# Scaling softmax exponentials by their inverse sums before the transposes, in a fused attention and mixture-of-experts kernel

## The edit

The 16 blocks of exponentials are divided by their sums on VectorE, in two halves (`divide`), before TensorE transposes them. The route of the inverse sums (`inverse_sums`, `transpose_sums`, `keep_l`) goes. The values product writes its columns in another order, so that two 128 x 256 operations with a mask of one column combine it. The values product stands after half of the third expert block instead of ahead of it. ScalarE takes over the copy of the old values (`move_halo`) and the upper part of x (`x_hi`) from VectorE.

```diff
 # ScalarE
-            def keep_l(t):
-                act.wait_ge(s["l_ps"], t + 1)
-                copy(lT[:, :], S[:, 0, :]).then_inc(s["l_kept"], 1)
+            def move_halo(t):
+                copy(v0[0:WIN, :], v1[WIN:P, :]).then_inc(s["halo_moved"], 1)
+
+            def x_hi(t):
+                act.wait_ge(s["xT_ps"], t + 1)
+                act.wait_ge(s["v_ps"], t)
+                copy(xTh[:, :, :].rearrange("p c k -> p (c k)"), FM[:, 0:D]).then_inc(s["xTh_ready"], 1)
...
                 attention_hi(i)
-                if ahead:
+                if ahead >= 1:
+                    move_halo(i + 1)
                     gelu(i + 1, 2)
                     keep_q(i + 1)
+                if ahead >= 2:
+                    x_hi(i + 2)
+                if ahead >= 1:
                     gelu(i + 1, 3)
 # VectorE
+            def x_lo(t):
+                dve.wait_ge(s["xTh_ready"], t - 1)
+                V.tensor_tensor(xTl[:, :, :].rearrange("p c k -> p (c k)"), FM[:, 0:D],
+                                f32(xTh[:, :, :].rearrange("p c k -> p (c k)")), ALU.subtract).then_inc(s["xT_ready"], 1)
...
-            def inverse_sums(t):
-                dve.wait_ge(s["exp_done"], t * 2 + 2)
-                step(V.reciprocal(rl[:, :], lsum[:, :]), cur[0])
-                for eo in range(2):
-                    q = slice(eo * WIN, (eo + 1) * WIN)
-                    V.tensor_copy(rlw[q, :, :, eo, :], rl[q, :].rearrange("p (j a) -> p a j", j=HP).unsqueeze(3).to_broadcast([WIN, 4, HP, DH])
-                                  ).then_inc(s["rlw_ready"], 1)
+            def divide(t, half):
+                dve.wait_ge(s["exp_done"], t * 2 + half + 1)
+                n = slice(half * NU // 2, (half + 1) * NU // 2)
+                step(V.reciprocal(rl[:, n], lsum[:, n]), cur[0])
+                ex = e_sb[:, half * NP // 2:(half + 1) * NP // 2, :, :].rearrange("p u a k -> p (u a) k")
+                V.tensor_tensor(ex, ex, rl[:, n].unsqueeze(2).to_broadcast([P, NU // 2, WIN]), ALU.mult).then_inc(s["e_scaled"], 1)
...
             def attention_rows(t):
                 dve.wait_ge(s["pv_ps"], t + 1)
-                dve.wait_ge(s["l_kept"], t + 1)
-                step(V.tensor_tensor(lT[:, :].rearrange("p (a c) -> p a c", a=2), S[:, 2:4, 0:D],
-                                     lT[:, :].rearrange("p (a c) -> p a c", a=2), ALU.mult), cur[0])
-                pv4 = lT[:, :].rearrange("p (a g e q) -> p g a e q", a=2, g=DC, e=2)
-                V.tensor_tensor(at[:, :].rearrange("p (g a q) -> p g a q", g=DC, a=2),
-                                pv4[:, :, :, 0, :], pv4[:, :, :, 1, :], ALU.add).then_inc(s["at_ready"], 1)
+                pv = S[:, 2:4, 0:D].rearrange("p a (e r) -> p a e r", e=2)
+                rows = at[:, :].rearrange("p (a r) -> p a r", a=2)
+                step(V.tensor_scalar(rows, pv[:, :, 0, :], owner[:, 0:1], None, ALU.mult), cur[0])
+                V.scalar_tensor_tensor(rows, pv[:, :, 1, :], owner[:, 1:2], rows, ALU.mult, ALU.add).then_inc(s["at_ready"], 1)
...
+                divide(i, 0)
                 expert_evicted(i)
+                divide(i, 1)
                 weights_low(i)
-                inverse_sums(i)
                 weights_high(i)
...
 # TensorE
             def transpose_exp(t, half):
-                pe.wait_ge(s["exp_done"], t * 2 + half + 1)
+                pe.wait_ge(s["e_scaled"], t * 2 + half + 1)
...
                 transpose_exp(i, 1)
                 if ahead >= 1:
-                    hidden(i + 1, 1, 0, HIDDEN // 2)
-                transpose_sums(i)
-                if ahead >= 1:
-                    hidden(i + 1, 1, HIDDEN // 2, HIDDEN)
+                    hidden(i + 1, 1)
+                    hidden(i + 1, 2, 0, HIDDEN // 2)
                 values_product(i)
                 if ahead >= 1:
-                    hidden(i + 1, 2)
+                    hidden(i + 1, 2, HIDDEN // 2, HIDDEN)
                 if ahead >= 2:
                     pe.wait_ge(s["y_evicted"], i + 2)
                     transpose_x(i + 2)
                 if ahead >= 1:
-                    pe.wait_ge(s["l_kept"], i + 1)
                     transpose_qk(i + 1)
                 project_out(i)
```

More of the change, by code:

```diff
@@ L110, in attention_and_experts @@
         warm = sb("warm", [P, 1])
-        rlw = sb("rlw", [P, 4, HP, 2, DH])
         aTh, aTl = sb("aTh", [P, DC, P], F32R), sb("aTl", [P, DC, P], F32R)
@@ L200, in attention_and_experts @@
             gap_ready gap_exp wtop_ready xs_ready xT_ps xT_ready qk_ps qk_biased sq_ready ss_ready qw_ready
-            qkn_ready v_ps v_ready qkT_ps khalo_ready q_kept k_kept s_ps merged max_ready
-            exp_done pT_ps pT_low pT_high rlw_ready l_ps l_kept pv_ps at_ready aTh_ready aT_ready o_ps acc_done xres_loaded
+            qkn_ready v_ps halo_moved xTh_ready v_ready qkT_ps khalo_ready q_kept k_kept s_ps merged max_ready
+            exp_done pT_ps pT_low pT_high e_scaled pv_ps at_ready aTh_ready aT_ready o_ps acc_done xres_loaded
             xres_ready xg_loaded gT_ps gTh_ready gT_ready h_ps h_evicted h_split y_ps y_evicted y_stored
@@ L564, in exponentials, with turn @@
                     jj, ag = u // 4, u % 4
+                    of = (jj * DC + ag % DC) * 2 + ag // DC
                     ex = nc.scalar.activation(e_sb[:, jj * DC + ag % DC, ag // DC, :], S[:, jj, ag * P:ag * P + WIN], ACT.Exp,
-                                              bias=nmax[:, u:u + 1], accum_out=lsum[:, u:u + 1])
+                                              bias=nmax[:, u:u + 1], accum_out=lsum[:, of:of + 1])
                     if u % (NU // 2) == NU // 2 - 1:
                         ex.then_inc(s["exp_done"], 1)
-            def keep_l(t):
-                act.wait_ge(s["l_ps"], t + 1)
-                copy(lT[:, :], S[:, 0, :]).then_inc(s["l_kept"], 1)
+            def move_halo(t):
[4 more added lines that the diff above has]
+                copy(xTh[:, :, :].rearrange("p c k -> p (c k)"), FM[:, 0:D]).then_inc(s["xTh_ready"], 1)
             def attention_hi(t):
                 act.wait_ge(s["at_ready"], t + 1)
-                copy(aTh[:, :, :].rearrange("p c t -> p (c t)"), at[:, :]).then_inc(s["aTh_ready"], 1)
-            def turn(e, i, last, ahead=1):
+                copy(aTh[:, :, :].rearrange("p c (a q) -> p c a q", a=2), at[:, :].rearrange("p (a c q) -> p c a q", a=2, c=DC)).then_inc(s["aTh_ready"], 1)
+            def turn(e, i, last, ahead=2):
                 if last:
@@ L587, in turn @@
                     gelu(i + 1, 0)
-                keep_l(i)
                 if ahead:
@@ L604, in _ @@
                 turn(e, e * UE + (UE - 1), True)
-            with act.Fori(NT - UE, NT - 1) as i:
+            with act.Fori(NT - UE, NT - 2) as i:
                 turn(NE - 1, i, False)
+            turn(NE - 1, NT - 2, False, ahead=1)
             turn(NE - 1, NT - 1, False, ahead=0)
@@ L629, in _ @@
             V.memset(kT[:, :, :], 0.0)
-            V.memset(rlw[:, :, :, :, :], 0.0)
             def statistics(g):
@@ L720, in values @@
                 bv_b = qkv_bias[:, 2 * D:3 * D]
-                step(V.tensor_copy(v0[0:WIN, :], v1[WIN:P, :]), cur[0])
+                if isinstance(t, int) and t == 0:
+                    step(V.tensor_copy(v0[0:WIN, :], v1[WIN:P, :]), cur[0])
+                else:
+                    dve.wait_ge(s["halo_moved"], t)
                 dve.wait_ge(s["v_ps"], t + 1)
@@ L807, in _ @@
             base += steps[0]
-            PER = 1 + 1 + 1 + 1
+            PER = 1 + 1 + 1
             blocks = S[:, :, :].rearrange("p j (u k) -> p (j u) k", k=P)
@@ L849, in attention_rows @@
                 dve.wait_ge(s["pv_ps"], t + 1)
-                dve.wait_ge(s["l_kept"], t + 1)
-                step(V.tensor_tensor(lT[:, :].rearrange("p (a c) -> p a c", a=2), S[:, 2:4, 0:D],
-                                     lT[:, :].rearrange("p (a c) -> p a c", a=2), ALU.mult), cur[0])
-                pv4 = lT[:, :].rearrange("p (a g e q) -> p g a e q", a=2, g=DC, e=2)
-                V.tensor_tensor(at[:, :].rearrange("p (g a q) -> p g a q", g=DC, a=2),
-                                pv4[:, :, :, 0, :], pv4[:, :, :, 1, :], ALU.add).then_inc(s["at_ready"], 1)
+                pv = S[:, 2:4, 0:D].rearrange("p a (e r) -> p a e r", e=2)
+                rows = at[:, :].rearrange("p (a r) -> p a r", a=2)
+                step(V.tensor_scalar(rows, pv[:, :, 0, :], owner[:, 0:1], None, ALU.mult), cur[0])
+                V.scalar_tensor_tensor(rows, pv[:, :, 1, :], owner[:, 1:2], rows, ALU.mult, ALU.add).then_inc(s["at_ready"], 1)
             def attention_lo(t):
                 dve.wait_ge(s["aTh_ready"], t + 1)
-                V.tensor_tensor(aTl[:, :, :].rearrange("p c t -> p (c t)"), at[:, :],
-                                f32(aTh[:, :, :].rearrange("p c t -> p (c t)")), ALU.subtract).then_inc(s["aT_ready"], 1)
```

(9 more changed lines are left out.)

## The program it belongs to

```python
x = x + _L0_attn_ref(layernorm(x), ...) + _L0_ffn_ref(layernorm(x), ...)
# attention, for each head
scores = jnp.where(invalid, neg_inf, einsum('bhqd,bhkd->bhqk', rms(q), rms(k)) / sqrt(D))
...
attn = jax.nn.softmax(scores, axis=-1)
out = jnp.einsum('bhqk,bhkd->bhqd', attn, v)
return out.transpose(0, 2, 1, 3).reshape(B, T, E) @ wo + bo
# experts, in 8 chunks of the routed rows
h = gelu(chunks @ W1)        # 256 -> 1024
eo = h @ W2                  # 1024 -> 256
```

## The kernel as it stood

| what | us |
|---|---|
| median of three runs (lowest, highest) | 1480.43 (1477.64, 1482.52) |
| the profiled execution: its own time / span of its trace | 1478.82 / 1477.0 |
| TensorE busy in the stretch from 700 to 880 us | 174.13 of 180.00 |
| VectorE / ScalarE / GpSimd busy in the same stretch | 139.21 / 130.99 / 130.80 |
| combining the values product, mean (L851, L854) | 0.692, 0.457 |
| reciprocal of 16 sums, mean (L838) | 0.244 |
| split of a 128 x 512 block in SBUF, mean (L739) | 0.716 |

### One profiled run, no edit

How to read it: one execution, slowest core, us unless ns; L and a number is a source line. 1 busy time by engine, 2 the same in 40 slices (tenths; PEclk the granted TensorE clock), 3 DMA queues, 4 the chain that set the end, 5 groups by cost and what they waited for, 6 DMA issues and landing times.

```text
span 1477.0 us, 42876 instructions
## 1 busy us (share of the span) xinstructions
PE 1311.0 (89%) x15407; PEld 1220.0 (83%) x15408; DVE 1135.2 (77%) x2075; ACT 995.7 (67%) x3191; POOL 969.2 (66%) x925
## 2 busy tenths in 40 slices
PE   5747999999999999999999999999999999999910
PEld 5737999889998999898988999899989998899800
DVE  7695777877787777877787778877787777877778
ACT  4655777677776777776776777677777778677600
POOL 6307777777777777776777776777777777776500
PEclk8978999999999999999999999999999999999955
DMA  9601111111021011111110012111111012011099
GB/s 301 227 1 61 30 36 64 58 36 36 28 89 36 30 34 64 53 36 36 60 60 32 28 36 88 32 36 36 60 57 36 32 60 64 26 36 36 23 323 366
DMA packets 68557, 102.66 MB, mean 70 GB/s; under 512 B 7593, under 2 KB 50097, under 8 KB 68529
## 3 DMA queue, kind: packets, MB, share of 16 engines
q1 hardware_dynamic: 47536, 60.33, 12.0%
q0 software_dynamic: 12288, 33.57, 7.3%
q10 hardware_dynamic: 8704, 8.39, 1.6%
HBM read 68.71 MB, written 33.55 MB: 69 GB/s over the span
## 4 chain that ended last, share of the span: by engine, by line
PE 62%; DVE 16%; issue 10%; DMA 4%; POOL 3%; ACT 3%; DVEq 1%; SPq 1%; POOLq 0%; ACTq 0%
PE ffn_ps L1098 18%; PE hidden_ps L1046 17%; PE attn_ps L946 10%; PE scores_ps L1126 4%; PE scores_ps L1105 3%; DVE hl L739 3%; DMA out_dram<-raw 3%; ACT scratch L565 3%; PE scores_ps L1038 2%; PE scores_ps L1113 2%; DVE v L724 2%; PE hidden_ps L1032 1%; DVE xTl L697 1%; DVE scratch L766 1%; DVE xTh L696 1%
## 5 line engine op out<-in xcount | busy, mean ns | idle before, releaser
L400 POOL TENSOR_TENSOR rms<-rms,minus_half 128x32 f32<-128x32 f32 x64 | 349.4, 5460 | 5.3
L565 ACT ACTIVATE scratch<-scores_ps,nmax 128x64 f32<-128x64 f32 x1024 | 303.8, 350 | 66.7 <-DVE nmax L819 66.6
L1046 PE MATMUL hidden_ps<-gTh,w1h 128*128 128x256 f32 x1024 | 309.7, 302 | 1.5 <-issue 1.5
L1098 PE MATMUL ffn_ps<-w2h,hh 128*128 128x256 f32 x1024 | 289.7, 283 | 1.6 <-DVE w2l L733 1.6
L1046 PE MATMUL hidden_ps<-gTl,w1h 128*128 128x256 f32 x1024 | 287.1, 280 | 0.0
L1046 PE MATMUL hidden_ps<-gTh,w1l 128*128 128x256 f32 x1024 | 286.6, 280 | 0.0
L1098 PE MATMUL ffn_ps<-w2h,hl 128*128 128x256 f32 x1024 | 284.0, 277 | 0.0
L1098 PE MATMUL ffn_ps<-w2l,hh 128*128 128x256 f32 x1024 | 283.9, 277 | 0.0
L565 ACT ACTIVATION_READ_ACCUMULATOR scratch<-scores_ps,nmax 128x1 f32 x1024 | 249.6, 244 | 0.0
L541 ACT ACTIVATE hf<-hidden_ps 128x512 f32<-128x512 f32 x256 | 153.0, 598 | 130.0 <-PE hidden_ps L1046 123.4
L1046 PEld LDWEIGHTS hidden_ps<-gTh,w1h 128*128 128x128 f32 x1024 | 193.5, 189 | 14.4 <-issue 14.4
(11 more groups left out here) (179 smaller groups left out, 3003.3 us busy)
## 6 DMA issues: line engine op xcount, KB each, us to landing
raw<-in_L_ffn_W_dram SPq DMA_DIRECT2D x32, 512.0 KB, 4.0
xn_all<-in_L_attn_x_dram SPq DMA_DIRECT2D x16, 512.0 KB, 8.9
normed_rows<-xn_all SPq DMA_DIRECT2D x16, 512.0 KB, 7.2
xres<-in_L_attn_x_dram SPq DMA_DIRECT2D x64, 128.0 KB, 2.1
side<-expert_rows SPq DMA_DIRECT2D x16, 512.0 KB, 5.7
out_dram<-raw ACTq DMA_DIRECT2D x32, 256.0 KB, 6.0
hf<-expert_rows SPq DMA_DIRECT2D x8, 512.0 KB, 5.7
xy<-expert_rows SPq DMA_DIRECT2D x8, 512.0 KB, 5.7
```

The source lines that it names most:

```text
L400: step(nc.gpsimd.tensor_tensor(rms[:, :], rms[:, :], minus_half[:, :].to_broadcast([P, 2 * H]), ALU.pow), base)
L565: ex = nc.scalar.activation(e_sb[:, jj * DC + ag % DC, ag // DC, :], S[:, jj, ag * P:ag * P + WIN], ACT.Exp, bias=nmax[:, u:u + 1], accum_ ...
L1046: return MM(HB[:, q % 2, (f % 2) * UNIT:(f % 2 + 1) * UNIT], (w1h, w1l, w1h)[k][:, c, f * P:(f + 1) * P], (gTh, gTh, gTl)[k][:, c, :], sta ...
L1098: last = MM(FM[:, n * D:(n + 1) * D], h[:, c, rows], w[:, c, :], start=(c == 0 and k == 0), stop=(c == FCH - 1 and k == 2))
```

## Forecast, written ahead of the run

TensorE was taken to bound the turns; 0.82 us saved against new waits of 0.2 and 0.45 us gave -0.17 us a turn, 11 us over 64 turns, less 1 to 2 us given back: 1471 us, between 1450 and 1490.

## On the chip

Change in run time: +0.39%.

The changed kernel takes 1486.32 us (median; 1485.08 to 1490.11), the kernel before 1481.51 us over the same comparison. The ratio is 1.0039, with a 95% interval of 1.0023 to 1.0055: slower by 0.4%, where 11 us of gain had been forecast.

A forecast was written before the change was run, and what follows sets the result against it.

The forecast's parts named there:

- The wait ahead of the q and k projection: TensorE's 0.38 us wait for the lower part of x on VectorE, forecast to go as VectorE loses some 0.7 us.
- The transposes of the sums: Four transposes of the inverse sums, removed from TensorE's list, forecast to save 0.44 us a turn.
- The wait for the second half of the division: New TensorE wait before the second transposes: divided exponentials ready near 804.4, TensorE there near 804.2, about 0.2 us.
- The wait for the output projection: New TensorE wait of about 0.45 us: 0.70 us less cover after the values product, way about 0.25 us shorter.
- The cover of 0.70 us: Half an expert block that no longer covers the way from values product to output projection, 0.70 us less cover.
- this way had no slack: Before the output projection: the lower part ended at 810.10 and the projection began right then.
- The two operations that combine the product: Two 256-wide operations of 0.42 us in place of 0.69 and 0.46, making the way about 0.25 us shorter.
- The first half of the exponentials: Ahead of the first transposes: ends at 800.99 and is divided by about 802.1, just in time.
- These two kinds of turn: The 7 turns that also load weights, where exponentials already come late, were to give back about 1 to 2 us.
- the sum: Saving and two new waits per turn: -0.82 + 0.2 + 0.45 = -0.17 us, 11 us over 64 turns.
- The way named for the other side: Both divisions 0.4 us later than reckoned every turn, between other VectorE work, ending near 1490 us; slower overall given 0.23.

## Afterwards

### Why the prediction was wrong

The main cause of the slowdown: TensorE saves 0.92 us in an ordinary turn, that is one that neither loads weights nor follows one that does (0.43 and 0.45 as below, and 0.04 ahead of the first transposes of the exponentials), and loses 1.01 us to waits that are new or longer (0.48 and 0.53 as below). The division now stands between the exponentials and their transposes, and the values product was put so late that what the output projection needs is not ready. With only the two copies moved to ScalarE the old kernel took 1451.24 us, 30 us less. The division in place of the transposed sums, with the new way of combining the product, took 14 of these back (1465.64 us with both), and the later values product another 21 (1486.32 us). The prediction forecast 1471 us and had the sign wrong.

- The wait ahead of the q and k projection, for the lower part of x, was to go: 0.38 us. Right. It went wholly, and the way from the scores to that projection got 0.43 us shorter.
- The transposes of the sums were to save 0.44 us. Right: the way from the second transposes to the values product went from 2.39 to 2.71 us though it took in a half block of 0.71 us, so 0.39 us came off it; without the 0.06 us that the second transposes take longer after a wait (counted in the next point) it is 0.45 us.
- The wait for the second half of the division, ahead of the second transposes of the exponentials, was put at 0.2 us. This is the step that failed: it measured 0.42 us, and 0.06 us more for those transposes. The division came as reckoned, 1.01 us after the last exponential where 1.05 had been allowed. What was wrong is the time at which TensorE comes to it. It was read in one turn of the kernel before, and from the chain of waits, which begins a stage where the one ahead ends (804.58 us), not from the timeline (804.41). In that turn the second expert layer also ran longer: 7.61 us from the q and k projection to the first transposes, where most ordinary turns took 7.41 and the mean was 7.45. Both made TensorE come late, by up to 0.37 us together, and so the wait small; exponentials that ended 0.16 us earlier after the scores took part of this back. With the division left out, the wait was gone and the ordinary turn was 0.35 us shorter.
- The wait for the output projection was put at 0.45 us: it got 0.53 us longer. The cover of 0.70 us was right, and so was it that this way had no slack: the kernel before already held TensorE there for some 0.2 us, which its list of waits does not show. The two operations that combine the product took 0.48 us each, not 0.42, so the way to the projection became 0.19 us shorter (1.19 to 1.00 us from the start of the first to the end of the second), not 0.25; with 0.42 the prediction's own figures would have given 0.31. With the values product back at its old place alone the kernel took 1465.64 us, and this wait did not appear.
- The first half of the exponentials was to be divided just in time. Right in ordinary turns: the first transposes came 7.41 us after the q and k projection, with no wait. In the 7 turns that load weights they waited 0.8 us, and in the turns behind those 1.5 to 1.7 us (0.5 to 0.8 before). These two kinds of turn still gave nothing back, where 1 to 2 us in all had been allowed: they took 21.40 and 21.67 us, before 21.35 and 21.78. In the turns that load weights, the wait for x rows from GpSimd, which comes later in the turn, fell from 1.7 to 1.2 us.

So the sum was to be -0.82 + 0.2 + 0.45 = -0.17 us a turn, and it was -0.92 + 0.48 + 0.53 = +0.09. The waits were the forecast ones; of the error of 0.26 us the wait for the division makes 0.28, the other terms nearly cancel. The way named for the other side was that both divisions come late by 0.4 us, because they stand in VectorE's list between other work, with an end near 1490 us. That is not what happened: the first half came in time in ordinary turns, and the second began 0.02 us after the last exponential (809.83 and 809.81 us); TensorE was earlier than reckoned. That 1490 us lies near the measured 1486 is luck.

What the sum could not show is that the terms depend on each other. Moving the copies back to VectorE in the changed kernel cost 13 us, not 30: the wait of 0.43 us for the lower part of x came back, and the wait for the division fell from 0.42 to 0.16 us, since TensorE then comes to it 0.42 us later after the scores, and the exponentials end only 0.16 us later (9.94 in place of 9.78 us). Of 0.42 us saved on TensorE between the scores and that transpose, 0.26 us thus turned into a longer wait there.

It stays open whether the division could be made free by other places in VectorE's list; that was not tried. Why the second expert layer ran some 0.2 us longer in part of the turns of the kernel before, no run shows.

### What to carry to other kernels

Work that is put between a producer and the engine that sets the time must fit the slack of that one handoff after the change: a saving ahead of it moves the bound engine forward, and takes from the slack what does not bring the producer forward too (here 0.26 of 0.42 us). Read that slack as a mean over the ordinary turns and between two marks of the same view, since here some 0.3 us, misread in a single turn, decided the sign. A change made of three parts is worth timing part by part: here one part alone gave 30 us, and the other two hid it.

### What the runs showed of the hardware

With the division left out, TensorE fell to 1.2 GHz inside otherwise dense work, after a wait of 2.26 to 2.28 us for GpSimd, in five of the eight turns with that wait. After the waits of 1.4 to 1.7 us in the same place of the kernel before, and of the kernel with the moves to ScalarE alone, the granted clock stayed at 1.00 in all eight of each. Where the clock fell, the turn took 23.2 us, and 21.66 where it did not. A wait longer by 0.6 us so brought, in five turns, 1.5 us more behind it.

The Trainium skill, "TensorE: Matmul & The Clock Gate", section "HAM oscillation — how this bites in real kernels", describes a fall to half rate that idle gaps of TensorE bring, with the cost paid at each gap. The trace agrees for five of eight waits: behind one of them the granted clock was 0.66 and 0.69, and such a turn lost 1.5 us. Why five of eight equal waits brought the fall, and three did not, no run here shows.
